# A bias tile written into PSUM by ScalarE in place of bias matmuls, and single-bank hand-offs in a two-layer graph network

**Trace summary.** The page is one execution under the profiler, slowest core; times in us unless marked ns, Lnnn a source line. Parts: engine busy times, 40 slices in busy tenths (PEclk is TensorE's granted clock), DMA queues, the critical chain, the costliest instruction groups (busy, mean ns, idle before and its releaser), DMA issues.

```text
span 487.1 us, 6778 instructions
## 1 busy us (share of the span) xinstructions
PE 438.5 (90%) x2401; PEld 371.5 (76%) x2401; DVE 368.7 (76%) x704; ACT 297.8 (61%) x472; POOL 94.3 (19%) x218
## 2 busy tenths in 40 slices
PE   2589998987798999999899999999999999989983
PEld 1567874446798989898688888899998887867762
DVE  6888877888675775647999887777787958677674
ACT  1467857818654464539998876757665655554342
POOL 3999500004474728000000000000000000000000
PEclk9999998997999999999999999999999999999998
DMA  8900000000000000000000000000001010011102
GB/s 272 280 1 0 0 1 0 1 0 0 1 1 0 3 1 1 0 1 1 1 0 1 1 1 1 1 0 1 0 2 44 1 44 22 22 35 53 44 22 65
DMA packets 17291, 11.28 MB, mean 23 GB/s; under 512 B 575, under 2 KB 17134, under 8 KB 17262
## 3 DMA queue, kind: packets, MB, share of 16 engines
q1 hardware_dynamic: 17180, 10.88, 7.7%
q10 hardware_dynamic: 82, 0.02, 0.0%
HBM read 6.71 MB, written 4.19 MB: 22 GB/s over the span
## 4 chain that ended last, share of the span: by engine, by line
PE 64%; DVE 20%; ACT 7%; POOL 5%; issue 2%; DMA 1%; DVEq 0%; ACTq 0%; POOLq 0%
PE ps L427 18%; PE ps L429 17%; PE ps L428 17%; PE ps L507 5%; ACT gate L818 3%; DVE gate L1269 2%; PE ps L596 2%; PE ps L595 2%; PE ps L594 2%; POOL lnt L369 1%; DVE x_row L1316 1%; DVE gate L1343 1%; DVE gate L1349 1%; DVE h_lo L1289 1%; POOL normed L382 1%
## 5 line engine op out<-in xcount | busy, mean ns | idle before, releaser
L818 ACT ACTIVATE gate<-ps,lbias 128x512 f32<-128x512 f32 (+2 forms) x252 | 147.7, 657 | 79.9 <-PE ps L429 73.8
L427 PE MATMUL ps<-h_hi,wl_hi 128*128 128x512 f32 (+2 forms) x252 | 94.9, 377 | 5.2 <-DVE x_row L1316 3.9
L428 PE MATMUL ps<-h_lo,wl_hi 128*128 128x512 f32 (+2 forms) x252 | 93.1, 369 | 0.0
L429 PE MATMUL ps<-h_hi,wl_lo 128*128 128x512 f32 (+2 forms) x252 | 92.9, 369 | 0.0
L1343 DVE TENSOR_TENSOR gate<-gate 128x512 f32<-128x512 f32 (+2 forms) x36 | 22.0, 612 | 50.5 <-ACT gate L818 50.5
L427 PEld LDWEIGHTS ps<-h_hi,wl_hi 128*128 128x128 f32 x252 | 47.6, 189 | 15.5 <-issue 6.0
L427 PE MATMUL ps<-mid_hi,wl_hi 128*128 128x512 f32 (+2 forms) x144 | 52.0, 361 | 1.6 <-DVE mid_lo L1289 1.6
L429 PEld LDWEIGHTS ps<-h_hi,wl_lo 128*128 128x128 f32 x252 | 47.6, 189 | 7.0
L428 PEld LDWEIGHTS ps<-h_lo,wl_hi 128*128 128x128 f32 x252 | 47.6, 189 | 5.9
L428 PE MATMUL ps<-mid_lo,wl_hi 128*128 128x512 f32 (+2 forms) x144 | 51.6, 358 | 0.0
L429 PE MATMUL ps<-mid_hi,wl_lo 128*128 128x512 f32 (+2 forms) x144 | 51.5, 358 | 0.0
(11 more groups left out here) (179 smaller groups left out, 951.4 us busy)
## 6 DMA issues: line engine op xcount, KB each, us to landing
out_dram<-x_row SPq DMA_DIRECT2D x16, 256.0 KB, 2.3
x_row<-in_x_dram SPq DMA_DIRECT2D x3, 1024.0 KB, 11.2
x_row<-in_x_dram SPq DMA_DIRECT2D x2, 512.0 KB, 5.1
raw_l<-in_L_gnn_Wih_dram SPq DMA_DIRECT2D x4, 256.0 KB, 6.2
raw_l<-in_L_gnn_Whh_dram SPq DMA_DIRECT2D x3, 256.0 KB, 5.0
raw_a<-in_adj_dram SPq DMA_DIRECT2D x1, 256.0 KB, 2.7
raw<-in_L_gnn_W_dram SPq DMA_DIRECT2D x2, 128.0 KB, 7.3
raw_g<-in_L_gnn_Wg_dram SPq DMA_DIRECT2D x2, 64.0 KB, 6.3
```

The costliest lines, as they stand in the source:

```text
L427: pe.matmul(dst, w_hi, m_hi, start=start, stop=False, skip_group_check=True)
L428: pe.matmul(dst, w_hi, m_lo, start=False, stop=False, skip_group_check=True)
L429: return pe.matmul(dst, w_lo, m_hi, start=False, stop=stop, skip_group_check=True)
L818: act.activation(gate[:, u % SLOTS, f, 0:cols], ps[:, bank_of(u, f), 0:cols], ACT.Tanh if f == 2 else ACT.Sigmoid, bias=lbias[:, col:col + ...
```

**Starting point.**

| what | value |
|---|---|
| median of 3 runs | 487.41 us (487.39 to 489.08) |
| profiled execution | 488.97 us, span 487.1 us |
| TensorE matmul busy | 438.5 us (90%) |
| VectorE busy | 368.7 us (76%) |
| ScalarE busy | 297.8 us (61%) |
| GpSimd busy | 94.3 us (19%) |
| shares of the chain that ended last | PE 64%, DVE 20%, ACT 7%, POOL 5% |
| bias matmuls, first to last | 125.8 to 215.3 us, 64 in all |

**Reference program.**

```python
h = relu(layernorm(x))                      # x: 32 graphs x 256 nodes x 128, adj: 256 x 256
x = x + L0(h, adj)                          # A_hat, W1, batchnorm, relu, W2, batchnorm
h = relu(layernorm(x))
h = relu(einsum('ts,bsh->bth', adj, h @ Wg0 + bg0))     # the change acts on
h = relu(einsum('ts,bsh->bth', adj, h @ Wg1 + bg1))     # these two lines
for p in range(1, 5):                       # LSTM over windows of p nodes, last state written back
    h[:, p-1::p][:nw] = lstm_last(Wih[p-1], Whh[p-1], bih[p-1], bhh[p-1], windows(h, p))
return x + h
```

**Change tried.** The bias matmuls and the preparation of their operands go. `bias_rows` holds, for each layer, the row sums times the bias vector, made once by VectorE. ScalarE copies it into the two banks of a group (`seed`), and the products add to it. r now lies in banks 4 to 7 and u in banks 0 to 3; the transposes of the next rows go to banks 0 to 3 too. Aggregate, r and u leave PSUM as two instructions of 512 columns with a signal each. `write_whole` is a pair of matmuls per k that write banks 4 to 7 once ahead of the first seeds.

```diff
             def first_weights(i, k):
-                pe.wait_ge(agg2_tail, 2 * i + k + 1)
+                pe.wait_ge(seeded_1, 2 * i + k + 1)
                 for c in range(2):
-                    dst = ps[:, 2 * k + c, :]
-                    for n in range(2):
-                        pe.matmul(dst[:, n * N:(n + 1) * N], bg_r[:, 0, :], rs_rows[:, :], start=n == 0, stop=False,
-                                  skip_group_check=True)
+                    pe.wait_ge(agg2_tail, 2 * (2 * i + k) + c + 1)
+                    dst = ps[:, 4 + 2 * k + c, :]
                     cols = slice(c * BANK, (c + 1) * BANK)
-                    last = three(dst, wg_hi[:, 0, :], wg_lo[:, 0, :], s_hi[:, k, cols], s_lo[:, k, cols], False, True)
-                last.then_inc(r_ps, 1)
+                    three(dst, wg_hi[:, 0, :], wg_lo[:, 0, :], s_hi[:, k, cols], s_lo[:, k, cols],
+                          False, True).then_inc(r_ps, 1)
             def second_weights(i, k, rows_too):
-                pe.wait_ge(r_tail, 2 * i + k + 1)
...
                 for n in range(GB * TT):
+                    if n % 4 == 0:
+                        pe.wait_ge(r_tail, 2 * (2 * i + k) + n // 4 + 1)
...
-                    dst = ps[:, 4 + 2 * k + n // 4, (n % 4) * P:(n % 4 + 1) * P]
+                    dst = ps[:, 2 * k + n // 4, (n % 4) * P:(n % 4 + 1) * P]
...
-                last.then_inc(u_ps, 1)
+                    if n % 4 == 3:
+                        last.then_inc(u_ps, 1)
             def second_aggregate(i, k):
-                pe.wait_ge(u_tail, 2 * i + k + 1)
-                for c in range(2):
-                    for n in range(2):
-                        pe.matmul(ps[:, 4 + 2 * k + c, n * N:(n + 1) * N], bg_r[:, 1, :], rs_rows[:, :],
-                                  start=n == 0, stop=False, skip_group_check=True)
+                pe.wait_ge(seeded_2, 2 * i + k + 1)
                 for b in range(GB):
+                    if b % 2 == 0:
+                        pe.wait_ge(u_tail, 2 * (2 * i + k) + b // 2 + 1)
...
+            def write_whole(k):
+                pe.wait_ge(x1_ready, 4 + k)
+                for c in range(2):
+                    last = pe.matmul(ps[:, 4 + 2 * k + c, :], ident_r[:, :], wl_hi[:, 0, :, :].rearrange("p q c -> p (q c)"),
+                                     start=True, stop=True, skip_group_check=True)
+                last.then_inc(whole_bank, 1)
...
             def aggregated_head(i, k):
                 act.wait_ge(agg2_ps, 2 * i + k + 2)
-                act.activation(s_hi[:, k, :], both(2 * k), ACT.Copy).then_inc(agg2_head, 1)
+                for c in range(2):
+                    act.activation(s_hi[:, k, c * BANK:(c + 1) * BANK], ps[:, 2 * k + c, :], ACT.Copy).then_inc(agg2_head, 1)
...
+            def seed(layer, k, done):
+                act.activation(both(4 + 2 * k).rearrange("p (b t) -> p b t", b=GB),
+                               bias_rows[:, layer, :].unsqueeze(1).broadcast_to((P, GB, N)), ACT.Copy).then_inc(done, 1)
+            def seed_1(i, k):
+                if i == 0:
+                    act.wait_ge(whole_bank, k + 1)
+                else:
+                    act.wait_ge(h_tail, 2 + 2 * (i - 1) + k + 1)
+                seed(0, k, seeded_1)
+            def seed_2(i, k):
+                act.wait_ge(r_tail, 2 * (2 * i + k + 1))
+                seed(1, k, seeded_2)
...
             def graph_layers(i, more, batch_too, aggregated):        # ScalarE
                 if not aggregated:
                     aggregated_head(i, 0)
+                seed_1(i, 0)
                 aggregated_head(i, 1)
+                seed_1(i, 1)
                 for k in range(2):
                     first_weights_head(i, k)
+                seed_2(i, 0)
                 second_weights_head(i, 0)
+                seed_2(i, 1)
...
-            split(rs_r[:, :], rs_l[:, :], ps[:, 7, 0:N]).then_inc(rs_read, 1)
...
+            for layer in range(2):
+                last = dve.tensor_scalar(bias_rows[:, layer, :], ps[:, 7, 0:N], vec[:, R_BG + layer:R_BG + layer + 1], None,
+                                         ALU.mult)
+            last.then_inc(rs_read, 1)
```

More of the change, by code:

```diff
@@ L43, in gnn_lstm_kernel @@
     R_BHH = R_BIH + SKIP * GATES
-    ROWS = R_BHH + SKIP * GATES
+    R_BG = R_BHH + SKIP * GATES
+    ROWS = R_BG + 2
     ctx = ExitStack()
@@ L73, in gnn_lstm_kernel @@
         ones = at("ones", [P, P], F32, AT_Z2 + 16 * KIB)
-        rs_r = at("rs_r", [P, N], F32R, AT_Z2 + 17 * KIB)
-        rs_l = at("rs_l", [P, N], F32R, AT_Z2 + 18 * KIB)
-        bg_l = at("bg_l", [P, 2, P], F32R, AT_Z2 + 19 * KIB)
         ahat_hi = at("ahat_hi", [P, TT, N], F32R, AT_Z2 + 20 * KIB)
@@ L80, in gnn_lstm_kernel @@
         raw_g = at("raw_g", [P, 2, D], F32, AT_Z2 + 29 * KIB)
-        raw_bg = at("raw_bg", [P, 2, D], F32, AT_Z2 + 30 * KIB)
         raw_v = at("raw_v", [ROWS, D], F32, AT_Z2 + 31 * KIB)
@@ L127, in gnn_lstm_kernel @@
         wg_lo = sb("wg_lo", [P, 2, P], F32R)
-        bg_r = sb("bg_r", [P, 2, P], F32R)
-        rs_rows = sb("rs_rows", [P, N], F32R)
+        bias_rows = sb("bias_rows", [P, 2, N])
         vec = sb("vec", [P, ROWS])
@@ L153, in sem @@
             return ctx.enter_context(nc.semaphore(name))
-        ld_adj, ld_w1, ld_w, ld_vec, ld_bg, ld_lstm = (sem(n) for n in ("ld_adj", "ld_w1", "ld_w", "ld_vec", "ld_bg", "ld_lstm"))
+        ld_adj, ld_w1, ld_w, ld_vec, ld_lstm = (sem(n) for n in ("ld_adj", "ld_w1", "ld_w", "ld_vec", "ld_lstm"))
         LOADS = [(0, GB), (GB, GB)] + [(c * CB, CB) for c in range(1, CHUNKS)]
@@ L163, in gnn_lstm_kernel @@
         rs_read = sem("rs_read")
+        whole_bank = sem("whole_bank")
+        seeded_1, seeded_2 = sem("seeded_1"), sem("seeded_2")
         ident_ready = sem("ident_ready")
@@ L316, in _ @@
                 sp.dma_start(raw_l[:, SKIP + w - 1, :, :], Whh[w].rearrange("(q p) d -> p q d", p=P)).then_inc(ld_lstm, 16)
[L317 to L320, removed]
             for c, t, half in PIECE:
@@ L335, in _ @@
                                base=0, pattern=[[-1, P]], channel_multiplier=1).then_inc(const_ready, 1)
-            pool.memset(raw_bg[:, :, :], 0.0).then_inc(const_ready, 1)
             pool.memset(ones[:, :], 1.0).then_inc(const_ready, 1)
-            pool.memset(rs_rows[:, :].bitcast(F32), 0.0).then_inc(const_ready, 1)
             pool.memset(powers[:, :], -0.5).then_inc(const_ready, 1)
-            pool.wait_ge(const_ready, 6)
+            pool.wait_ge(const_ready, 4)
             links = {"value": 0}
@@ L438, in aggregate @@
                 last.then_inc(done, 1)
-            pe.wait_ge(const_ready, 5)
+            pe.wait_ge(const_ready, 3)
             pe.wait_ge(ld_adj, 16)
@@ L474, in _ @@
                         last.then_inc(z1_ps, 1)
-            pe.wait_ge(ld_vec, 16 * 8)
+            pe.wait_ge(ld_vec, 16 * 10)
             pe.wait_ge(z1_sb, 2 + 2 * NG)
@@ L562, in rows_ahead @@
                 pe.wait_ge(y_ready, 2 * i + 5 + k + 1)
-                pe.wait_ge(h_tail, 2 * i + k + 1)
                 pe.wait_ge(x1_ready, 2 * i + 4 + k)
-                rows_again(k, 4 + 2 * k)
+                pe.wait_ge(agg2_tail, 2 * (2 * i + k + 1))
+                rows_again(k, 2 * k)
             def aggregate_rows(i, k):
@@ L572, in first_weights @@
             def first_weights(i, k):
-                pe.wait_ge(agg2_tail, 2 * i + k + 1)
+                pe.wait_ge(seeded_1, 2 * i + k + 1)
                 for c in range(2):
-                    dst = ps[:, 2 * k + c, :]
-                    for n in range(2):
-                        pe.matmul(dst[:, n * N:(n + 1) * N], bg_r[:, 0, :], rs_rows[:, :], start=n == 0, stop=False,
-                                  skip_group_check=True)
+                    pe.wait_ge(agg2_tail, 2 * (2 * i + k) + c + 1)
+                    dst = ps[:, 4 + 2 * k + c, :]
                     cols = slice(c * BANK, (c + 1) * BANK)
-                    last = three(dst, wg_hi[:, 0, :], wg_lo[:, 0, :], s_hi[:, k, cols], s_lo[:, k, cols], False, True)
-                last.then_inc(r_ps, 1)
+                    three(dst, wg_hi[:, 0, :], wg_lo[:, 0, :], s_hi[:, k, cols], s_lo[:, k, cols],
+                          False, True).then_inc(r_ps, 1)
             def second_weights(i, k, rows_too):
-                pe.wait_ge(r_tail, 2 * i + k + 1)
                 if rows_too:
                     pe.wait_ge(x1_ready, 2 * i + 5 + k + 1)
-                else:
-                    pe.wait_ge(h_tail, 2 * i + k + 1)
                 for n in range(GB * TT):
+                    if n % 4 == 0:
+                        pe.wait_ge(r_tail, 2 * (2 * i + k) + n // 4 + 1)
                     cols = slice(n // TT * N + n % TT, (n // TT + 1) * N, TT)
-                    dst = ps[:, 4 + 2 * k + n // 4, (n % 4) * P:(n % 4 + 1) * P]
+                    dst = ps[:, 2 * k + n // 4, (n % 4) * P:(n % 4 + 1) * P]
```

(65 more changed lines are left out.)

**After the run.** Run time went down by 0.88%.

The changed kernel takes 484.67 us (median of 6 runs, 483.13 to 485.78) against 488.25 us of the kernel before, run beside it (6 runs, 487.32 to 489.12). The ratio is 0.9912, 95% interval 0.9888 to 0.9937: 0.9% faster. The quotient of the two medians, 0.9927, lies in that interval. The spans of the two profiled executions are 482.9 and 487.1 us.

The account below looks back on a forecast made before the run. TensorE was taken to set the pace of the graph layers' rounds. Bias matmuls saved 5.8 us in rounds 1 to 3 and 0.4 in round 0, less 2.0 of new idling: 4.2 us, so 483.2 us, range 480.3 to 487.5.

Parts of the forecast that it names:

- The main cause: the bias matmuls leave TensorE: Graph-layer rounds: 64 bias matmuls, 7.7 us, leave TensorE; 5.8 us counted for rounds 1 to 3.
- What falls idle instead: Second group's first product: starts no sooner, so TensorE idles 0.5 us a round, about 2 us in all.
- Round 0: First graph-layer round: TensorE has gaps and write_whole adds four matmuls, so only 0.4 of 1.9 us counted as gain.
- The hand-offs by single banks: Second group's first tail: about 0.9 us sooner by banks, but ScalarE's seed, some 1.0 us, leaves the start no sooner.
- Splitting is cheap: Heads and tails: VectorE pays 0.14 us more for each of six tails a round; ScalarE about 1 us.
- ScalarE's room: Graph-layer rounds: 4.2 us of seeds and about 1 us for the split put ScalarE near 17 of 21 us.
- The strongest way to a slower end: ScalarE holds heads behind seeds awaiting tails; TensorE waits 3 us more each round, 491.7 us; slower given 0.12.

**Why the prediction was right, and which terms were mis-sized.**

The prediction was 483.2 us, 4.2 us or 0.86% less, since TensorE sets the pace of the graph layers and 64 bias matmuls leave it. Measured were 0.9% less by the ratio (0.7% by the two medians), and 4.89 us less in the stage of the graph layers.

**The main cause: the bias matmuls leave TensorE. Right.** In a round at full clock TensorE has 1.88 us less work and stands idle 0.19 us longer (0.71 against 0.52), which is the 1.69 us that the round lost. With the 64 matmuls alone taken out of the kernel before (and both biases left out of the result), the stage of the four rounds fell from 102.23 to 97.35 us, and the kernel to 0.9906 of its time. The changed kernel's stage takes 97.34 us and it runs at 0.9912. By the chain of waits the matmuls are 16 times 0.48 us, or 7.7 us; 4.9 us of that came out as time. The prediction counted 1.92 us a round in rounds 1 to 3 ahead of the new waits, close to the 1.88 us.

That the two stages agree to 0.01 us is chance, as their rounds do not. The change has two parts, the bias moved from TensorE to ScalarE (the seeds) and the hand-offs by single banks, and each was also run alone. What a round lost or gained, by the stretch in which its products lie:

| change of length against the kernel before | round 0 | round 1 | round 2 | round 3 |
|---|---|---|---|---|
| bias matmuls taken out, nothing in their place | -1.18 us | -0.87 us | -1.39 us | -1.44 us |
| seeds in their place, hand-offs by two banks | -0.07 us | -0.79 us | -0.91 us | -0.95 us |
| hand-offs by single banks, bias matmuls kept | +0.04 us | -0.24 us | -0.79 us | -0.79 us |
| both: the change | -0.39 us | -1.12 us | -1.69 us | -1.69 us |

In rounds 1 to 3 the two parts add up to the change within 0.1 us. So in a full round somewhat over half of the gain is the matmuls replaced by seeds, and the rest is the hand-offs.

**What falls idle instead: right in kind, too large.** The prediction said that the second group's first product would start no sooner, since ScalarE writes that group's seed behind the whole head, so that the 0.5 us of the other group's bias turn into waiting, in each round. In rounds 2 and 3 the wait is indeed for the seed, but it grew only from 0.52 to 0.71 us. The start did come sooner: 2.34 us after the head's start before (179.10 to 181.44 us), 2.06 us after the change (177.76 to 179.82). The seed takes 1.04 us behind the split head, where the whole tail took 1.24 behind the whole head. So the term was 0.2 us a round and not 0.5, in rounds 2 and 3. With the order of that seed and that head exchanged in rounds 1 to 3, the round fell from 20.93 to 20.36 us and the stage lost 1.20 us more, all of it in rounds 2 and 3: this one place in ScalarE's order held that much of the gain back.

**Round 1: a wait that the prediction did not name.** It lost 1.12 us where rounds 2 and 3 lost 1.69. The transposes of the next rows now go to the banks in which the aggregate lay, and TensorE stands 0.72 us there for the aggregate's tail. In that stretch TensorE is 1.84 us less busy (21.19 us against 23.03) and idle for 0.72 us where it was not idle before, which makes the 1.12 us.

**Round 0: 0.1 us longer by the forecast (a gain of 0.4 less a wait of 0.5), 0.39 us shorter by measurement.** With the matmuls alone taken out it lost 1.18 us, so the gain was under-counted and the seeds took much of it back. The first wait for a tail, 2.37 us, became one of 1.63 us for the seed, but that seed stands ahead of the second group's rows on ScalarE, whose head started 10.90 us after the first head of the stage instead of 10.55, and the aggregate behind it waits 1.30 us instead of 0.36. Of these 0.35 us, 0.15 came already with the first aggregate's head (7.30 us after the start instead of 7.15), where TensorE's clock rose a little later in that execution. The pair of matmuls that writes a pair of banks ahead of the second seed takes 0.46 us on the chain. The Trainium skill, in "PSUM — Partial Sum Buffer", section "The four PSUM rules", bears on why such matmuls are there: a product without the first-matmul flag adds where an earlier matmul has left a bit set and overwrites elsewhere, and writes of ScalarE do not set that bit. No run here leaves them out.

**The hand-offs by single banks: not sized apart, and larger than they looked.** The prediction saw in them no sooner start, and so no gain of their own. With them alone, bias matmuls kept, the stage lost 1.78 us. With the seeds and two-bank hand-offs it lost 2.72 us, and with both 4.89 us. So seeds, the writing of whole banks and the new places in PSUM cost 2.16 us against leaving the bias out, and the hand-offs pay for that with 2.17 us. In these sums the clock at the start of the stage has a part: it made the trace with two-bank hand-offs 0.46 us longer than that of the kernel before up to the first aggregate's head, and the changed kernel's 0.15. What seeds, whole banks and new places each cost was not run apart. The other explanation, that the hand-offs make all of the gain and the matmuls lay in waits, falls by the rounds: hand-offs alone give 0.79 of 1.69 us. The prediction's full round was to lose 1.42 us (1.92 less 0.5). That is more than the 0.91 us lost without the hand-offs and less than the 1.69 us lost with them.

**Splitting is cheap: right.** VectorE's pair of tails takes 1.29 us in place of 1.24, ScalarE's pair of heads 1.09 in place of 1.03 to 1.04. The Trainium skill, in "ScalarE: Activation LUTs", section "What ACT_TABLE_LOAD costs", gives 186 ns and 0.833 ns for each element of an instruction with immediate scale and bias, of which about 93 ns overlap with the next. By that an estimate of the second instruction's price is 93 ns; the 0.06 us measured is less.

**ScalarE's room: right.** It went from 11.63 of 22.62 us in the round to 15.75 of 20.93 us. The strongest way to a slower end that was seen, 3 us of new waits in each round behind ordered seeds, did not come about; the waits for seeds are 1.63 us in round 0 and 0.71 us in rounds 2 and 3.

**At the end 4.2 us were forecast and 4.2 us are left of the span**, but as 4.89 us of the stage less 0.17 us ahead of it and 0.5 us behind it, which the prediction did not have. That the figures meet is luck: the executions of the changed kernel alone range over 2.65 us, and by the two medians the gain is 3.58 us.

**What to carry to other kernels.**

Where one engine is busy for nearly the whole of a stage, count what leaves it in full and then look for the next thing that each of its starts waits for: here 7.7 us of matmuls left, and 4.9 us came out when nothing took their place. Work moved to an engine with room is not free if it stands in that engine's order between a result and its consumer; the same seed in three rounds cost 1.20 us more behind the head than ahead of it. Where two things change at once, run each alone: here the hand-offs gave 0.79 us a round with the bias matmuls and 0.78 us with the seeds, so they could have been had, and sized, without the move.

**What the runs showed of the hardware.**

**A wait of TensorE costs more than its idle time.** The timeline of TensorE in the kernel before, at the second group's first product (start, duration, line, tile, count, idle before with its releaser), and then that of the kernel with single-bank hand-offs alone, at the same product:

```profile
180.31 0.39 PE L428 MATMUL ps<-s_lo,wg_hi 128*128 128x512 f32 x1
180.53 0.39 PE L429 MATMUL ps<-s_hi,wg_lo 128*128 128x512 f32 x1
181.44 0.51 PE L578 MATMUL ps<-rs_rows,bg_r 128*128 128x256 f32 x2 [0.52 <-DVE s_lo L1167]
181.78 0.40 PE L427 MATMUL ps<-s_hi,wg_hi 128*128 128x512 f32 x1
```

```profile
180.37 0.39 PE L428 MATMUL ps<-s_lo,wg_hi 128*128 128x512 f32 x1
180.59 0.39 PE L429 MATMUL ps<-s_hi,wg_lo 128*128 128x512 f32 x1
180.82 0.40 PE L578 MATMUL ps<-rs_rows,bg_r 128*128 128x256 f32 x2
181.05 0.40 PE L427 MATMUL ps<-s_hi,wg_hi 128*128 128x512 f32 x1
```

Matmuls that follow each other start 0.23 us apart though each is shown 0.39 us long. Over the wait the starts are 0.91 us apart, and the bias matmuls behind it take 0.34 us to the next start instead of 0.23. From the last start ahead of the wait to L427 it is 1.25 us against 0.46: 0.79 us for a wait that is listed with 0.52. That is just what the round lost when the wait went, 22.62 to 21.83 us. A short wait need not be listed at all: with the second group's seed written ahead of its head, the starts at this product are 0.51 us apart and no idle time is shown.

**At the start of the stage the clock rose at another moment in each of these traces.** Eight transposes between the two halves of the first aggregate are the same in every kernel. Read from the traces of four kernels (columns: their time from first start to last end, the granted clock in two windows of the trace, and the start of the first aggregate's head after the first head of the stage):

| kernel | eight transposes | clock, 120 to 122 us | clock, 122 to 124 us | first aggregate's head |
|---|---|---|---|---|
| before | 1.46 us | 0.66 | 1.00 | 7.15 us |
| changed | 1.57 us | 0.54 | 1.00 | 7.30 us |
| seeds, two-bank hand-offs | 1.86 us | 0.50 | 0.89 | 7.61 us |
| single-bank hand-offs, bias matmuls kept | 1.91 us | 0.50 | 0.68 | 7.92 us |

In the last of these the delay was taken up by what follows: the next head of the second group's rows started 10.56 us after the first head of the stage, against 10.55 before. In the two with seeds it started 10.90 and 11.14 us after it. So a comparison of round 0 between two traces holds differences of the clock that no change made; in rounds 1 to 3 the clock is at 1.00 in all of these traces.

**The clock can fall ahead of the last few matmuls, or not.** The very last products of the kernel are eight transposes behind 2.9 us of waiting. Windows of the end, before and then after (columns as above; the clock is the third number from the right):

```profile
481.00:482.00 1.00, 0.00 (x0) 0.00 (x0) 1.00 (x2) 0.00 (x0) 0.00 (x0) 1.00 0.00 0
482.00:483.00 1.00, 0.88 (x7) 0.77 (x8) 0.75 (x3) 0.00 (x0) 0.00 (x0) 1.00 0.00 0
483.00:484.00 1.00, 0.31 (x3) 0.07 (x1) 1.00 (x2) 0.00 (x0) 0.00 (x0) 0.59 0.50 144
```

```profile
476.00:477.00 1.00, 0.00 (x0) 0.00 (x0) 0.70 (x1) 0.27 (x1) 0.00 (x0) 0.92 0.00 0
477.00:478.00 1.00, 0.56 (x3) 0.59 (x4) 0.85 (x2) 0.00 (x0) 0.00 (x0) 0.50 0.00 0
478.00:479.00 1.00, 1.00 (x7) 0.98 (x5) 0.44 (x1) 0.00 (x0) 0.00 (x0) 0.50 0.18 53
```

After the same wait the clock stood at 1.00 (2.4 GHz) in the one execution and at 0.50 (1.2 GHz) in the other, and the eight transposes took 1.19 us and 1.94 us. They took 1.19 us also with single-bank hand-offs alone and with seeds and two-bank hand-offs, 1.50 us with the second seed moved ahead, and 1.94 us with the bias matmuls taken out. So the time goes neither with the seeds nor with the hand-offs, and nothing here ties it to the change. Of the 0.52 us that the stage's gain lost behind it, 0.48 lie behind the start of these transposes. The Trainium skill, in "TensorE: Matmul & The Clock Gate", section "What's actually happening", says that the clock has just two levels, set by how busy the array has lately been; the two levels are those of these rows.
